# A table cut in 7 low and 14 high parts, and one more column found by TensorE, in the first layer of a graph network

## What was changed

The 98 rows of the table per partition are cut into 7 lows of 14 highs in place of 8 lows of 12 or 13 highs. So 14 matmuls of 462 columns find a column, and the node number is split by a multiplication with 147 and a shift in place of masks. The number of found columns of a group goes from 17 to 18, that of gathered ones from 45 to 44. The weighing and the scan are done in two halves of 16 features, after picks 0 to 3, and the halves share two PSUM banks in place of the four of the whole. Found columns have four banks. The index list of group g + 4 is loaded once the gathers of group g have landed and its codes are taken, and no longer after ScalarE's copy of group g.

```diff
@@ -64,7 +64,7 @@
 FAR = 4.0e6
 SLOPE = 0.01
 S0, H0 = 0, 1
-PC, BATCH, PARTS0, PARTS1 = 17, 4, 2, 3
+PC, BATCH, PARTS0, PARTS1 = 18, 4, 2, 3
 AHEAD0 = 6
 LOWS_H = 4
 KP = K - PC
@@ -72,11 +72,15 @@
 FP = D + 1
 COLS0 = (GROUPS - NB) * PC
 BATCHES0 = COLS0 // BATCH
-HT = HIGHS + HIGHS % 2
+LOWS0 = 7
+SEVENTH = 147
+HIGHS0 = J // LOWS0
 TAIL0 = 6
+DH = D // 2
+DEEP = 4
...
-        onehot = [rounded(f"onehot{i}", [P, LOWS, BATCH * P], arena, place_at[0] + i * LOWS * BATCH * P)
+        onehot = [rounded(f"onehot{i}", [P, LOWS0, BATCH * P], arena, place_at[0] + i * LOWS0 * BATCH * P)
                   for i in range(2)]
-        place_at[0] += 2 * LOWS * BATCH * P
-        HEAD = TALL * FP * HT + (TAIL0 - TALL) * FP * (HIGHS - 1)
-        TAILS = (LOWS - TAIL0) * FP * (HIGHS - 1)
+        place_at[0] += 2 * LOWS0 * BATCH * P
+        ROWS = FP * HIGHS0
+        HEAD = TAIL0 * ROWS
+        TAILS = -(-(LOWS0 - TAIL0) * ROWS // 8) * 8
         heads = [rounded("part_high", [P, HEAD], shared, 0), rounded("part_low", [P, HEAD], h, 0)]
         tails = [rounded(f"part_tail{i}", [P, TAILS], arena, place_at[0] + i * TAILS) for i in range(PARTS0)]
...
-        b0t = by_column[:, 0:D * (K + 1)].rearrange("p (c k) -> p c k", k=K + 1)
-        assert D * (K + 1) <= 4 * 512
+        b0t = by_column[:, 0:DH * (K + 1)].rearrange("p (c k) -> p c k", k=K + 1)
+        assert DH * (K + 1) <= 2 * 512
         codes = ps[:, 4, 0:BATCH * P // 2].bitcast(fp16)
         neg0p, slope0 = (ps[:, 5, i * K:(i + 1) * K] for i in range(2))
         sum0 = ps[:, 5, 2 * K:3 * K + 1]
         x0b = sum0[:, 1:]
-        found = [ps[:, 6 + i, 0:HT * FP].rearrange("p (c a) -> p c a", a=HT) for i in range(2)]
+        found = [ps[:, i, 0:ROWS].rearrange("p (c a) -> p c a", a=HIGHS0) for i in (2, 3, 6, 7)]
         zp = ps[:, 0:2, :].rearrange("p b c -> p (b c)")[:, 0:Y * (K1 + 1)].rearrange("p (c k) -> p c k", k=K1 + 1)
...
             def store0(b, g, turn):
+                if g + NB < GROUPS:
+                    sp.wait_ge(s_g0[b], 16 * (K + KP * (turn - 1)))
+                    if turn > 1:
+                        sp.wait_ge(s_picked, (g - NB) * PC + 1)
+                    sp.dma_start(idx[:, b, :], src_c[:, bass.ds((g + NB) * K, K)]).then_inc(s_idx0[b], 16)
                 sp.wait_ge(s_r0, g + 1)
-                if g + NB < GROUPS:
-                    sp.dma_start(idx[:, b, :], src_c[:, bass.ds((g + NB) * K, K)]).then_inc(s_idx0[b], 16)
                 sp.dma_start(r0_c[:, bass.ds(g * K, K), :], r0).then_inc(s_r0_d[b], 16)
...
                 for half in range(2):
                     act.wait_ge(s_marked, 2 * n + half + 1)
-                    act.activation(onehot[n % 2][:, half * LOWS_H:(half + 1) * LOWS_H, :], marked[half], ACT.Copy) \
+                    count = min(LOWS_H, LOWS0 - half * LOWS_H)
+                    act.activation(onehot[n % 2][:, half * LOWS_H:half * LOWS_H + count, :], marked[half][:, 0:count, :], ACT.Copy) \
                         .then_inc(s_onehot, 1)
 
...
             def find(col):
                 n, c = col // BATCH, col % BATCH
-                if col >= 2:
-                    pe.wait_ge(s_picked, col - 1)
-                for a in range(LOWS):
-                    wide = HT if a < TALL else HIGHS - 1
+                if col >= DEEP:
+                    pe.wait_ge(s_picked, col - DEEP + 1)
+                for a in range(LOWS0):
                     for i in range(PARTS0):
-                        ins = nc.tensor.matmul(found[col % 2][:, :, 0:wide], onehot[n % 2][:, a, c * P:(c + 1) * P],
+                        ins = nc.tensor.matmul(found[col % DEEP], onehot[n % 2][:, a, c * P:(c + 1) * P],
                                                part_of_low(i, a), start=a == 0 and i == 0,
-                                               stop=a == LOWS - 1 and i == PARTS0 - 1)
+                                               stop=a == LOWS0 - 1 and i == PARTS0 - 1)
                 ins.then_inc(s_found, 1)
 
...
-                v.tensor_copy(b0t[:, :, 0], r0t[:, 0:D, K])
...
-            def weigh0(g):
+            def weigh0(g, half):
+                at = slice(half * DH, (half + 1) * DH)
+                rows = g0[g % NB][:, :, H0 + half * DH:H0 + (half + 1) * DH]
+                v.tensor_copy(b0t[:, :, 0], r0t[:, at, K])
                 v.wait_ge(s_x0, g + 1)
-                v.tensor_tensor(by_edge(b0t), g0[g % NB][:, :, H0:H0 + D], spread(x0b, [P, K, D]), ALU.mult) \
-                    .then_inc(s_g0_free, 1)
-                v.wait_ge(s_g0_free, g + 3)
-
-            def scan0(g):
-                if g > 0:
-                    v.wait_ge(s_r0, g)
-                v.tensor_tensor_scan(r0t[:, D, :], x0x[:, D, :], sum0, 0.0, ALU.mult, ALU.add)
-                v.tensor_tensor_scan(flat(r0t[:, 0:D, :]), flat(x0x[:, 0:D, :]), flat(b0t), 0.0, ALU.mult, ALU.add) \
-                    .then_inc(s_scan0, 1)
-                v.wait_ge(s_scan0, g + 1)
+                ins = v.tensor_tensor(by_edge(b0t), rows, spread(x0b, [P, K, DH]), ALU.mult)
+                if half == 0:
+                    done(ins)
+                else:
+                    ins.then_inc(s_g0_free, 1)
+                    v.wait_ge(s_g0_free, g + 3)
+
+            def scan0(g, half):
+                at = slice(half * DH, (half + 1) * DH)
+                if half == 0:
+                    if g > 0:
+                        v.wait_ge(s_r0, g)
+                    v.tensor_tensor_scan(r0t[:, D, :], x0x[:, D, :], sum0, 0.0, ALU.mult, ALU.add)
+                ins = v.tensor_tensor_scan(flat(r0t[:, at, :]), flat(x0x[:, at, :]), flat(b0t), 0.0, ALU.mult, ALU.add)
+                if half == 0:
+                    done(ins)
+                else:
+                    ins.then_inc(s_scan0, 1)
+                    v.wait_ge(s_scan0, g + 1)
+
+            def sums0(g):
+                for half in range(2):
+                    weigh0(g, half)
+                    scan0(g, half)
 
             def take_codes(g):
                 v.wait_ge(s_idx0[g % NB], 16 * (g // NB))
                 of = idx[:, g % NB, KP:K]
-                done(v.tensor_scalar(code_u[:, :], of, LOWS * P - 1, None, ALU.bitwise_and))
-                v.tensor_copy(code[:, g % 2, :], code_u[:, :]).then_inc(s_code, 1)
-                done(v.tensor_scalar(high_u[:, :], of, 10, None, ALU.logical_shift_right))
-                done(v.tensor_tensor(high0[g % 2], spread(high_u[:, :], [P, PC, HIGHS]),
-                                     slots[:, 0:HIGHS].unsqueeze(1).to_broadcast([P, PC, HIGHS]), ALU.is_equal))
+                done(v.tensor_scalar(code_u[:, :], of, 7, None, ALU.logical_shift_right))
+                done(v.tensor_scalar(code_u[:, :], code_u[:, :], SEVENTH, None, ALU.mult))
+                done(v.tensor_scalar(high_u[:, :], code_u[:, :], 10, None, ALU.logical_shift_right))
+                v.scalar_tensor_tensor(out=code[:, g % 2, :], in0=high_u[:, :], scalar=-float(LOWS0 * P), in1=of,
+                                       op0=ALU.mult, op1=ALU.add).then_inc(s_code, 1)
+                done(v.tensor_tensor(high0[g % 2], spread(high_u[:, :], [P, PC, HIGHS0]),
+                                     slots[:, 0:HIGHS0].unsqueeze(1).to_broadcast([P, PC, HIGHS0]), ALU.is_equal))
 
             def mark(n, lows):
                 half = lows[0] // LOWS_H
@@ -1419,32 +1437,26 @@
                     v.wait_ge(s_onehot, 2 * (n - 1) + half + 1)
                 for a in lows:
                     ins = v.tensor_scalar(marked[half][:, a % LOWS_H, :], codes_s[n % 2], lowid[:, a:a + 1], None, ALU.is_equal)
-                if lows[-1] % LOWS_H == LOWS_H - 1:
+                if lows[-1] == LOWS0 - 1 or lows[-1] % LOWS_H == LOWS_H - 1:
                     ins.then_inc(s_marked, 1)
 
             def pick(g, i):
                 col = (g - NB) * PC + i
                 v.wait_ge(s_found, col + 1)
-                v.tensor_tensor(picked[col % 2], found[col % 2][:, :, 0:HIGHS],
-                                high0[g % 2][:, i, :].unsqueeze(1).to_broadcast([P, FP, HIGHS]),
+                v.tensor_tensor(picked[col % 2], found[col % DEEP],
+                                high0[g % 2][:, i, :].unsqueeze(1).to_broadcast([P, FP, HIGHS0]),
                                 ALU.mult).then_inc(s_picked, 1)
                 v.wait_ge(s_picked, col + 1)
                 done(v.tensor_reduce(g0[g % NB][:, KP + i, 0:FP], picked[col % 2],
                                      AX.X, ALU.add))
 
...
+            tab_low = tab[:, :, 0:FP].rearrange("p (b a) c -> p a c b", a=LOWS0)
...
+                mark(0, range(half * LOWS_H, min((half + 1) * LOWS_H, LOWS0)))
+
             for g in range(1, GROUPS):
                 to = g + NB - 1
                 more = to < GROUPS
@@ -1467,15 +1478,14 @@
                     if i == AHEAD0 and to + 1 < GROUPS:
                         take_codes(to + 1)
                     if c < 2 and n + 1 < BATCHES0:
```

(43 more changed lines are left out.)

## The computation

```python
h = jnp.maximum(_layernorm(x, axis=-1), 0.0)
s_src = h @ attn_w[:d]
s_dst = h @ attn_w[d:]
e = s_src[src] + s_dst[dst]
e = jnp.where(e >= 0, e, LEAKY_SLOPE * e)
m = jax.ops.segment_max(e, dst, num_segments=N)
ex = jnp.exp(e - m[dst])
denom = jax.ops.segment_sum(ex, dst, num_segments=N)
alpha = ex / denom[dst]
out = jax.ops.segment_sum(h[src] * alpha[:, None], dst, num_segments=N)
```

## Where the time went without the edit

| | value |
|---|---|
| time, median of 3 runs | 7868.15 us (7864.96 to 7870.71) |
| profiled execution | 7860.15 us, span 7858.3 us |
| granted TensorE clock, mean of the span | 0.816 of full speed |
| TensorE busy, weight loads | 5231.1 us, 3679.0 us |
| VectorE busy | 5385.7 us |
| ScalarE busy | 2932.1 us |
| GpSimd busy | 5567.0 us |
| first and last matmul that finds columns | 602.4 us, 3463.5 us |

### One profiled run, no edit

How to read it: one execution, slowest core, us unless ns; L and a number is a source line. 1 busy time by engine, 2 the same in 40 slices (tenths; PEclk the granted TensorE clock), 3 DMA queues, 4 the chain that set the end, 5 groups by cost and what they waited for, 6 DMA issues and landing times.

```text
span 7858.3 us, 73466 instructions
## 1 busy us (share of the span) xinstructions
PE 5231.1 (67%) x24220; PEld 3679.0 (47%) x24220; DVE 5385.7 (69%) x8839; ACT 2932.1 (37%) x4377; POOL 5567.0 (71%) x5870
## 2 busy tenths in 40 slices
PE   0008899999999999967746666555565665655553
PEld 0008888888888888853322222222222222222222
DVE  8436666766666676666557777777777777777772
ACT  0004444443444444335633333433333333333431
POOL 6777777777777777745357777777777777777776
PEclk9999999999999999988866666666666666666665
DMA  4412121121112112129955555555555555555552
GB/s 107 115 46 54 48 60 48 48 59 48 47 48 59 48 47 59 47 64 383 397 181 164 165 165 165 165 164 167 166 167 165 165 165 165 165 164 165 170 167 57
DMA packets 387440, 992.41 MB, mean 126 GB/s; under 512 B 169270, under 2 KB 215395, under 8 KB 366452
## 3 DMA queue, kind: packets, MB, share of 16 engines
q0 software_dynamic: 239520, 522.99, 26.4%
q1 hardware_dynamic: 147539, 464.72, 15.8%
HBM read 590.84 MB, written 395.35 MB: 125 GB/s over the span
## 4 chain that ended last, share of the span: by engine, by line
DVE 30%; PE 24%; POOL 21%; DMA 11%; issue 10%; ACT 4%; DVEq 0%; POOLq 0%; SPq 0%; ACTq 0%
PE ps L1074 22%; POOL arena L741 20%; DVE arena L1635 9%; DMA arena<-layer_rows,edge_row_index 6%; DMA layer_rows<-arena 3%; DVE arena L1402 3%; DVE arena L1597 2%; DVE aggregate_nodes L1595 2%; DVE arena L1630 2%; DVE ps L1394 1%; DVE h_nodes L1629 1%; ACT arena L907 1%; DVE aggregate_nodes L1428 1%; POOL dst_score_at_starts L777 1%; PE ps L1162 1%
## 5 line engine op out<-in xcount | busy, mean ns | idle before, releaser
L741 POOL DMA_INDIRECT arena<-layer_rows,edge_row_index x5364 | 5083.6, 948 | 1837.2 <-issue 1664.3
L1074 PE MATMUL ps<-part_high,onehot 128*128 128x396 f32 (+1 forms) x4896 | 1800.6, 368 | 227.3 <-DVE aggregate_nodes L1428 222.7
L1074 PE MATMUL ps<-part_low,onehot 128*128 128x396 f32 (+1 forms) x4896 | 1774.8, 363 | 0.0
L1162 PE MATMUL ps<-arena,weights_and_zeros 128*128 128x384 bf16 (+1 forms) x2144 | 829.1, 387 | 1196.5 <-ACT aggregate_nodes L993 1196.5
L1074 PEld LDWEIGHTS ps<-part_high,onehot 128*128 128x128 f32 x4896 | 954.4, 195 | 294.7 <-DVE aggregate_nodes L1428 145.0
L1074 PEld LDWEIGHTS ps<-part_low,onehot 128*128 128x128 f32 x4896 | 957.3, 196 | 38.5
L1428 DVE TENSOR_TENSOR aggregate_nodes<-ps,aggregate_nodes 128x429 f32<-128x429 f32 x816 | 491.4, 602 | 666.1 <-PE ps L1074 662.2
L1635 DVE COPY_PREDICATED arena<-ps,arena 128x3072 f32<-128x3072 uint32 (+2 forms) x405 | 904.2, 2233 | 29.3 <-DVE arena L1597 1.8
L1162 PEld LDWEIGHTS ps<-arena,weights_and_zeros 128*128 128x128 bf16 x2144 | 236.9, 110 | 1439.5 <-ACT aggregate_nodes L993 1231.8
L1162 PE MATMUL ps<-h_nodes,weights_and_zeros 128*128 128x384 bf16 (+1 forms) x2144 | 824.7, 385 | 0.0
L1162 PE MATMUL ps<-weights_and_zeros 128*128 128x384 bf16 (+1 forms) x2144 | 818.4, 382 | 0.0
(11 more groups left out here) (290 smaller groups left out, 7823.2 us busy)
## 6 DMA issues: line engine op xcount, KB each, us to landing
layer_rows<-arena SPq DMA_DIRECT2D x98, 1601.5 KB, 8.2
layer_scans<-weights_and_zeros SPq DMA_DIRECT2D x134, 768.0 KB, 4.1
arena<-layer_rows,edge_row_index POOLq DMA_INDIRECT x5364, 2.9
layer_scans<-arena SPq DMA_DIRECT2D x52, 1054.0 KB, 4.2
y_in_h_at_starts<-weights_and_zeros SPq DMA_DIRECT2D x52, 1023.0 KB
weights_and_zeros<-y_in_h_at_starts SPq DMA_DIRECT2D x134, 396.0 KB, 4.0
layer_rows<-weights_and_zeros SPq DMA_DIRECT2D x49, 64.0 KB
edge_row_index<-row_of_edge SPq DMA_DIRECT2D x134, 12.0 KB
```

What stands on the lines that cost most here:

```text
L741: pool.indirect_dma_start(tile, None, table, bass.IndirectOffsetOnAxis(ap=index, axis=0)) \
L1074: ins = nc.tensor.matmul(found[col % 2][:, :, 0:wide], onehot[n % 2][:, a, c * P:(c + 1) * P], part_of_low(i, a), start=a == 0 and i == 0, ...
L1162: ins = nc.tensor.matmul(found1[e][:, 0:wide * D], onehot1[:, a, e * P:(e + 1) * P], rows, start=a == 0 and i == 0, stop=a == LOWS - 1 and ...
```

## Measured

Faster: a run takes 3.0% less time than it did.

The changed kernel takes 7627.8 us (median of 4 runs, 7625.9 to 7631.6), the kernel before 7866.6 us (7859.0 to 7870.7) in the same comparison: a ratio of 0.9698, with a 95% interval of 0.9681 to 0.9715, so 239 us less. The profiled execution has a span of 7630.0 us.

The account below looks back on a forecast made before the run. TensorE was taken to bound the first layer's loop, GpSimd close behind: 2574 us of columns and transpositions plus 95 us for late one-hots made 2670 in place of 2862, hence 7685 us, with 7625 to 7765 at 8 in 10.

Parts of the forecast that it names:

- TensorE stands still for some 370 us, mostly on VectorE's picks, and four banks close most of the gaps: First layer's loop: TensorE idles some 370 us of 2862, mostly awaiting VectorE's picks; four PSUM banks should mostly close the gaps.
- 2 us a group, 95 in all, stay for late one-hots: First layer's loop: allowance of 2 us a group, 95 in all, for one-hots late when VectorE is catching up.
- A column is 2.92 us, 2574 us in all: TensorE, first layer: 14 x 0.208 = 2.92 us a column; 18 columns and 4.5 transpositions a group, 2574 us in all.
- The lost lows just pay for the eighteenth column: TensorE, first layer: the saving from fewer lows, 2.99 to 2.92 us a column, just covers one more found column a group.
- GpSimd is the second floor, 48 x 55.0 = 2638 us, and caps the gain near 240: First layer: 44 gathers of 1.249 us are 55.0 us a group, 2638 us in all, capping the gain near 240.
- GpSimd's 123.5 us of waits for lists go: First layer: GpSimd's 123.5 us of waits for index lists vanish, as the list no longer waits for the copy.
- Slower if an unbroken TensorE lost its clock: First layer: clock falling from 0.97 to 0.82 makes a column 3.45 us, the kernel about 8060 us; slower given 0.04.
- The second layer should stay as it is: Second layer: no change expected from the edit.

## Review

### Why the prediction was right, and where its steps missed

The measured outcome, 7627.8 us in place of 7866.6, comes from TensorE no longer standing still, or running at the lower clock, in the first layer's search for columns. It is busy for 2608.3 of 2609.0 us there, where it was busy for 2631 of 2862. At the pace it has with the old table and no waits (3.02 us a column) the kernel before needed 816 x 3.02 + 52 = 2516 us of matmuls. The other 346 us were 231 us of standing and 115 us of matmuls that took longer, most of that at the lower clock: its records have 198 us at that level before, which at half the speed cost up to 99 us, and none after. The changed kernel loses 1 us in place of 346, has 92 us more of matmuls to do (2608 - 2516), and its search is 253 us shorter.

Three parts of the change carry this, and what they bring nearly adds up. Four PSUM banks and the scan in halves alone, on the kernel before, bring 108 us (7759.0 us). The index list loaded early, alone, brings 74 us (7784.3 us). The changed kernel with 17 found and 45 gathered columns takes 7687.3 us, so the eighteenth found column brings 60 us: with it GpSimd has 48 gathers of 1.249 us less, and GpSimd is the limit once TensorE no longer waits. Taken back from the changed kernel, four banks for two cost 84 us, the list behind ScalarE's copy 137 us, and the old table 36 us.

- "TensorE stands still for some 370 us, mostly on VectorE's picks, and four banks close most of the gaps" (a pick is the operation of VectorE that frees a bank): the lost time is near, 346 us, but the reading was not sound. It took the busy time of the weight loads, 2489 us, for what the matmuls need; the busy time of the matmuls, 2631 us, leaves 231 us of standing, 222.7 of it for picks, and the rest was matmuls that took longer. The banks' part holds. With two banks put back, TensorE waits 67.6 us for picks in 119 short waits, and the search grows from 2609 to 2709 us. But the cause was not picks alone. With the early list alone and two banks the kernel is already 74 us faster.
- "2 us a group, 95 in all, stay for late one-hots": this term was mis-sized, and it is the main reason why the point, 7685 us, was 57 us too high. One wait of 4 us for one-hots is left in the whole search. The next term errs the other way, by 35 us, so the two misses cancel in part: that the point came so near is in part luck.
- "A column is 2.92 us, 2574 us in all": it is (2609 - 52) / 864 = 2.96 us, some 35 us more in all. A matmul of 462 columns is followed by the next after 0.211 us; the prediction reckoned with 0.208, which no row shown has: the pair that it read stands 0.21 us apart. The Trainium skill, in TensorE: Matmul & The Clock Gate, section Back-to-back issue gap, gives an isolated matmul at full clock N / 2.4 + 2.5 ns, by which an estimate for 462 columns is 195 ns. This stream, with a weight load of 188 ns before every matmul, takes 211 ns, and the measurement decides.
- "The lost lows just pay for the eighteenth column": they don't. By the prediction's own figures 18 columns at 2.92 us are 1.7 us a group more than 17 at 2.99; as measured, at 2.96 and 3.02 us, they are 1.9 us more. TensorE pays for that with time in which it stood still before. The new table is still worth something: with the table in 8 lows and all else of the change kept, the kernel takes 7664.1 us, 36 more, and TensorE is the limit with 98% of the chain. 14 matmuls in place of 16 save 2% of a column, not an eighth, as the same rows stream through.
- "GpSimd is the second floor, 48 x 55.0 = 2638 us, and caps the gain near 240": the floor is right, and it became the first one. The cap of 240 does not come out of that sum: 2862 - 2638 is 224 us, and that the measured gain is 239 is luck on this point. The chain through the search is 75.6% gathers and 24.3% the distance between them. With 17 found columns and 45 gathered ones the kernel takes 7687.3 us, 60 more, which is 48 gathers of 1.249 us. VectorE waits 18.2 us for the last rows.
- "GpSimd's 123.5 us of waits for lists go": they go, but they were not what the late list cost. Holding back only GpSimd's gathers until the copy leaves the time at 7626.1 us. Holding back only the found columns' part of the list gives 7765.7 us, the same as the whole list late (7765.3). The step that failed is that the prediction saw the list only as GpSimd's affair. Its other reader is VectorE, which makes the codes from it, and TensorE can't transpose them or find the next columns until they are there. The halved scan made this worse: VectorE comes to the codes 3.9 us after the scan's end, where it was 10.1 us with the whole scan, and ScalarE's copy and the list must fit in between. VectorE's waits for lists are 135 us before, and 213 us with four banks and the halves alone.
- "Slower if an unbroken TensorE lost its clock": the reverse. Unbroken, it is granted 1.00; it is 0.97 before, when it stands still often. "The second layer should stay as it is" holds: everything behind the first layer's loop takes 4348 us before and 4353 us after.

### What to carry to other kernels

When buffers let an engine run without waiting for them, list everything else it consumes. Here the index codes had to come earlier too: the buffers with the halved scan gave 108 us of the 239, the early list 74. When a long step is cut in pieces that end later, ask what waits for its end: here the list did, and its reader came 6 us sooner after that end. Before counting a wait as a cost, ask who else reads what is waited for. The engine with the long wait (GpSimd) had room, and the short operation on another engine (VectorE's codes) set the time. When the limits of two engines are within 2% of each other (2608 us of matmuls, 2638 us of gathers), work both sums out: the second one is where the gain ends. One column a group moved from TensorE to GpSimd cost 60 us.

### What the runs showed of the hardware

- TensorE's lower clock after a wait. With the list behind the copy, a wait of 3.32 us was followed by matmuls 0.39 us apart in place of 0.21, 1.2 in place of 2.4 GHz, and 56 matmuls took 13.36 us in place of 11.84. In the same run a wait of 3.34 us was followed by matmuls 0.21 us apart at a clock of 1.00. In the kernel before, a wait of 2.54 us (at 915.0 us) was followed by matmuls 0.38 us apart, at a mean clock of 0.51 from 914.8 to 918 us. With only the codes held until the copy, none of the 23 waits of up to 1.7 us for codes was followed by the lower clock. So the length of one wait does not decide it, and what does was not tested. The Trainium skill, in TensorE: Matmul & The Clock Gate, section HAM oscillation — how this bites in real kernels, tells of a loop whose waits for transfers let the engine start every next piece at the lower clock; the traces here agree only in part, as some pieces started at the full one.
- A transfer can cost more than its own time. With the codes held until the copy the kernel takes 7645.2 us, with their part of the list loaded only then 7765.7 us: 120 us for 48 transfers of 1.7 us in the median, 82 us in all.
- The cost of a found column goes by streamed columns: 14 matmuls of 462 columns take 2.96 us, 12 of 396 and 4 of 462 take 3.02 us, though they are two more matmuls and two more weight loads.
- GpSimd issued an indirect gather of 128 rows every 1.25 us, some 0.945 busy and 0.305 between, both in the kernel before and in the changed one, where TensorE and VectorE were busier.

Left open: four banks with the whole scan were not run, since the halves are what frees the banks. Two banks with the halves were: TensorE's waits for picks are 67.6 us there and 1.0 us at most, where two banks with the whole scan, the early list and the old table have 178.8 us, up to 3.8. Nor was it tried whether taking the codes later in the group would spare the early list.
